# Attention output products of four key tiles at a time, and the last expert's row load ahead of a signal

**Profile.** How to read it: one execution, slowest core, us unless ns; L and a number is a source line. 1 busy time by engine, 2 the same in 40 slices (tenths; PEclk the granted TensorE clock), 3 DMA queues, 4 the chain that set the end, 5 groups by cost and what they waited for, 6 DMA issues and landing times. The chain is left out here.

```text
span 945.7 us, 17499 instructions
## 1 busy us (share of the span) xinstructions
PE 874.0 (92%) x5629; PEld 666.7 (70%) x5629; DVE 573.6 (61%) x1071; ACT 388.6 (41%) x621; POOL 475.1 (50%) x383
## 2 busy tenths in 40 slices
PE   4998999999999899999999998989999999999960
PEld 3565667777775445666666645649999999999950
DVE  5336666767761625778778725626678667766214
ACT  0221345445455222455646561305446446545310
POOL 0000467767769220367667667184646656652033
PEclk9999999999999999999999998898999999999975
DMA  9249354435422030223334215731745654572035
GB/s 316 71 159 279 119 161 116 126 99 139 106 76 60 6 71 19 57 66 74 88 67 92 59 38 206 251 133 48 255 130 201 223 197 151 205 253 66 17 118 154
DMA packets 63065, 119.93 MB, mean 127 GB/s; under 512 B 13688, under 2 KB 46968, under 8 KB 62992
## 3 DMA queue, kind: packets, MB, share of 16 engines
q1 hardware_dynamic: 54416, 104.24, 36.6%
q10 hardware_dynamic: 6528, 8.49, 2.8%
q0 software_dynamic: 2048, 6.29, 2.1%
HBM read 66.82 MB, written 22.81 MB: 95 GB/s over the span
## 5 line engine op out<-in xcount | busy, mean ns | idle before, releaser
L1058 DVE TENSOR_REDUCE mhalf<-ps 128x1 f32<-128x512 f32 x384 | 243.8, 681 | 96.4 <-PE ps L741 92.6
L1294 ACT ACTIVATE prob<-ps 128x1024 f32<-128x1024 f32 x192 | 190.4, 1026 | 201.1 <-PE ps L762 97.2
L615 POOL TENSOR_TENSOR qf<-qf,prob 128x1024 f32<-128x1024 f32 x79 | 188.3, 2384 | 16.2 <-POOL qf L615 8.2
L741 PE MATMUL ps<-km,qm 96*128 96x512 f32 x384 | 144.0, 452 | 7.2 <-DVE mhalf L1058 6.0
L752 PE MATMUL ps<-qa,ka 97*128 97x512 f32 x384 | 145.9, 423 | 1.6 <-issue 1.3
L741 PEld LDWEIGHTS ps<-km,qm 96*128 96x128 f32 x384 | 112.9, 321 | 30.3 <-DVE mhalf L1058 13.2
L947 PE MATMUL ps<-w_hi,h 128*128 128x384 f32 x384 | 115.3, 341 | 0.6 <-DVE h L1214 0.6
L762 PE MATMUL ps<-prob,va 128*32 128x256 f32 x1536 | 107.5, 385 | 0.0
L676 POOL TENSOR_TENSOR w_lo<-w_raw,w_hi 128x384 fp32r<-128x384 f32 x96 | 104.5, 1117 | 0.0
L672 POOL CAST w_hi<-w_raw 128x384 fp32r<-128x384 f32 x96 | 51.4, 575 | 102.2 <-DMA w_raw<-in_w 102.2
L752 PEld LDWEIGHTS ps<-qa,ka 97*128 97x128 f32 x384 | 69.1, 190 | 47.2 <-ACT prob L1294 27.1
(11 more groups left out here) (152 smaller groups left out, 1341.0 us busy)
## 6 DMA issues: line engine op xcount, KB each, us to landing
w_raw<-in_w SPq DMA_DIRECT2D x48, 768.0 KB, 7.2
qa<-parts SPq DMA_DIRECT2D x72, 128.0 KB, 2.4
ka<-parts SPq DMA_DIRECT2D x72, 128.0 KB, 2.4
qb<-heads SPq DMA_DIRECT2D x12, 512.0 KB, 3.6
xs<-xs SPq DMA_DIRECT2D x9, 576.0 KB, 4.7
heads<-r_hi SPq DMA_DIRECT2D x6, 512.0 KB, 4.6
heads<-r_lo SPq DMA_DIRECT2D x6, 512.0 KB, 4.9
qm<-parts SPq DMA_DIRECT2D x24, 128.0 KB, 2.3
```

The source lines that it names most:

```text
L615: pool.tensor_tensor(acc[b], acc[b], prob[:, n % NP, :], ALU.add).then_inc(a_ok[L], 1)
L741: mm(ps[:, MAX_BANK[i], :], qm[b][0:kr, qt:N:TT], km[b][0:kr, half * HALF:(half + 1) * HALF], start=True, stop=True).then_inc(sm_ok[L], 1)
L1058: v.tensor_reduce(mhalf[:, b, qt, half:half + 1], ps[:, MAX_BANK[i], :], AX.X, ALU.max).then_inc(mx_ok[L], 1)
L1294: act.activation(prob[:, s % NP, :], ps[:, 3 + 2 * (s % 2):5 + 2 * (s % 2), :].rearrange("p a b -> p (a b)"), ACT.Exp).then_inc(p_ok[L], 1)
```

**Timings so far.**

| what | value |
|---|---|
| profiled execution, its span | 947.58 us, 945.7 us |
| busy: TensorE, VectorE, ScalarE, GpSimd | 92%, 61%, 41%, 50% |
| one head in the first attention stage (from the group at 244.13 us to that at 261.57) | 17.44 us |
| one head in the second attention stage (430.31 to 445.32 us) | 15.01 us |
| maxima by VectorE, line 1058 | 384, mean 681 ns, 243.8 us |
| first gather of `low`, first gather of `ys` | 906.09 us, 929.53 us |

**Task.**

```python
x = x + _L0_conv_ref(_gn(x), L0_conv_qkv_w, ...)      # softmax(q k^T * scale + rel_h + rel_w) v, projected
t = _to_tokens(x)
t = t + _L1_attn_ref(_ln_t(t), L1_attn_w_qkv, ...)    # softmax(q k^T / sqrt(384)) v, projected
# _L1_ffn_ref: softmax gate, two best experts, their weights scaled to a sum of 1
for e in range(8):
    h = relu(xr @ w1[e].T + b1[e])
    out = out + tok_w[:, e:e+1] * (h @ w2[e].T + b2[e])
```

**Patch.** The output products of key tiles 0 to 3 come after the scores of tiles 4 and 5, and those of tiles 4 to 7 after the scores of tiles 0 and 1 of the next head. The buffer of a tile comes from a table that alternates between two heads, and each exponential waits for the tile that used its buffer last. In the last expert, the row load is queued before the wait and the signal for the gathers of `low`.

```diff
+BUFFER = ((0, 1, 2, 3, 4, 5, 0, 1), (2, 3, 0, 1, 4, 5, 2, 3))
+LAST_IN = tuple(tuple(next((d, n) for d, n in [(0, n) for n in range(s - 1, -1, -1)] + [(1, n) for n in range(TT - 1, -1, -1)]
+                           if BUFFER[(b - d) % 2][n] == BUFFER[b][s]) for s in range(TT)) for b in range(2))
...
                     load_x(sp.snap(n + 1), row)
+                if e == NE - 1:
+
+                    sp.wait_ge(y_st, begin * 64 + 128)
+                    sp.sem_inc(low_all, 1)
...
-                if e == NE - 2:
-
-                    sp.wait_ge(y_st, end * 64 + 128)
-                    sp.sem_inc(low_all, 1)
...
-                    last = quarters(0, va[b][:, s, :], prob[:, s % NP, :], s == 0, s == TT - 1)
+                    last = quarters(0, va[b][:, s, :], prob[:, BUFFER[b][s], :], s == 0, s == TT - 1)
...
-                        if pair > 0:
-                            for s in (2 * pair - 2, 2 * pair - 1):
+                        if pair == 2:
+                            for s in range(TT // 2):
                                 out_product(h, b, s, adds)
-                        elif not first:
-                            for s in (TT - 2, TT - 1):
+                        elif pair == 0 and not first:
+                            for s in range(TT // 2, TT):
                                 out_product(h - 1, 1 - b, s, ADDS[L])
                             sums(h - 1, 1 - b, ADDS[L])
...
-                for s in (TT - 2, TT - 1):
+                for s in range(TT // 2, TT):
                     out_product(NH - 1, 1, s, ADDS_LAST)
...
-                        if s >= NP or not first:
-                            last_h, last_s = (h, s - NP) if s >= NP else (h - 1, max(n for n in range(TT) if n % NP == s))
+                        back, last_s = LAST_IN[b][s]
+                        if back == 0 or not first:
+                            last_h = h - back
                             act.wait_ge(pv_ok[L], TT * last_h + last_s + 1)
```

More of the change, by code:

```diff
@@ L610, in add_tiles @@
                         if n == 1:
-                            pool.tensor_tensor(acc[b], prob[:, 0, :], prob[:, 1, :], ALU.add).then_inc(a_ok[L], 1)
+                            pool.tensor_tensor(acc[b], prob[:, BUFFER[b][0], :], prob[:, BUFFER[b][1], :], ALU.add).then_inc(a_ok[L], 1)
                         else:
@@ L614, in add_tiles @@
                             pool.sem_inc(pool_in, 1)
-                            pool.tensor_tensor(acc[b], acc[b], prob[:, n % NP, :], ALU.add).then_inc(a_ok[L], 1)
+                            pool.tensor_tensor(acc[b], acc[b], prob[:, BUFFER[b][n], :], ALU.add).then_inc(a_ok[L], 1)
                     if not first:
@@ L770, in out_product @@
                         pe.wait_ge(va_ok[L], h + 1)
-                    last = quarters(0, va[b][:, s, :], prob[:, s % NP, :], s == 0, s == TT - 1)
+                    last = quarters(0, va[b][:, s, :], prob[:, BUFFER[b][s], :], s == 0, s == TT - 1)
                     if s > adds:
-                        last = quarters(1, ones[:, 0:HD], prob[:, s % NP, :], False, False)
+                        last = quarters(1, ones[:, 0:HD], prob[:, BUFFER[b][s], :], False, False)
                     last.then_inc(pv_ok[L], 1)
@@ L1293, in head @@
                                 act.wait_ge(a_ok[L], ADDS[L] * last_h + max(last_s, 1))
-                        act.activation(prob[:, s % NP, :], ps[:, 3 + 2 * (s % 2):5 + 2 * (s % 2), :].rearrange("p a b -> p (a b)"),
+                        act.activation(prob[:, BUFFER[b][s], :], ps[:, 3 + 2 * (s % 2):5 + 2 * (s % 2), :].rearrange("p a b -> p (a b)"),
                                        ACT.Exp).then_inc(p_ok[L], 1)
```

**Outcome.** Slower: a run takes 0.57% more time than it did.

The kernel after takes 954.14 us (median of 18 runs, 953.14 to 957.21) against 948.04 us before; the ratio is 1.0057 with a 95% interval of 1.004 to 1.0075. It is slower by about 6 us where 11 had been forecast.

| part, by starts of TensorE's matmuls (us) | before | after | difference |
|---|---|---|---|
| span's start to the first scores (line 754, now 759) | 104.3 | 106.5 | +2.2 |
| heads of the first stage, first to last of that line | 200.5 | 202.9 | +2.4 |
| second stage, last matmul of queries and keys to first of the projection | 201.5 | 215.6 | +14.1 |
| its projection, first to last matmul | 26.6 | 23.7 | -2.9 |
| last first-layer matmul to the span's end | 42.45 | 32.65 | -9.8 |

The account below looks back on a forecast made before the run. It took TensorE and VectorE, passing three PSUM banks of maxima, to bound both attention stages. 947.7 + 20 (second stage) + 3 (first) - 10 (tail) made about 960 us; predicted were 959 us, range 942 to 970.

Parts of the forecast that it names:

- The saving on entries into groups: TensorE, both attention stages: two product groups fewer save 0.7 us a head, some 16 us over 24 heads.
- The rows named for it: TensorE's timeline before: the 16-matmul group holds it 1.00 us, an eight 0.43, the score pair behind some 0.1 longer.
- VectorE as the limit of the second stage: Second attention stage: VectorE needs about 12 us per head; eight maxima in a row meet three banks, long groups follow.
- the term of +20 us for that stage: Second attention stage: 17.0 us a head instead of 15.0, about ten full heads, short last heads included.
- the stepping: Walking through one head with the profiled durations and 0.3 us handover: 17.0 us in the second stage, 17.8 in the first.
- Its 0.3 us from VectorE's end to the next matmul: Attention stages: the delay assumed between VectorE's end and TensorE's next matmul when estimating a head, 0.3 us.
- The first stage: First attention stage: 17.8 us a head instead of 17.4, about ten full heads, +3 us.
- The tail: Kernel's end: the 9.31 us wait for rows and about 1 us of slow matmuls go; about 10 us gained.
- the first gathers end early enough: Tail: the first gathers were taken to end early enough that about 10 us reach the end.

**Why the prediction was partly right: the direction held, the size did not.**

The forecast was 959 us, 11 us slower, with the greatest chance on slower by over 1%; measured were 954.14 us, 6 us slower, which is within 1%.

**The main cause.** The kernel is 6 us slower because grouping the output products four key tiles at a time costs 19 us, where the moved row load gains 10 and the rest of the change some 3 that are not clear of noise: the changed kernel takes 954.14 us, and 935.02 us with the products in pairs and all else kept. It costs because VectorE's maxima and TensorE share three PSUM banks. With each reduction shortened from 512 to 256 columns, from 675 to 417 ns, the cost disappears (919.0 us in groups of four key tiles, 921.74 us in pairs). TensorE now makes eight matmuls of maxima between two groups and waits for VectorE in the middle (0.86 and 0.44 us in one head), then spends 3.59 us in one product group, behind which VectorE has emptied the banks and idled 3.44 us instead of 2.13. In all, the banks held TensorE some 0.9 us in a head of the second stage before and 2.9 us after: a head was 15.01 and is 16.42 us, and the same work without bank waits takes 14.15 us in pairs and 13.49 us in groups of four, by the kernels with shortened reductions (13.49 is 14.14 less 0.65 us of waits that stay there). Of the 2.1 us more, the saving on entries gives back 0.65, which leaves the 1.41 us measured. The Trainium skill, "Perfetto Trace Analysis", section "Optimization Strategy", says of this sign that a gap that repeats on an engine that ought to be saturated can mean too little SBUF or PSUM for the next tile. Here the trace agrees: TensorE, busy 92% of the span, waits for a bank 18 times from 400 to 550 us, 10.5 us in all. That more banks would end it was not shown. Nor was the order of the banks tried, which the change left alone: bank 2 takes four of a head's 16 maxima, banks 0 and 1 six each.

**The saving on entries into groups: right.** The forecast put it at 0.7 us a head for two groups fewer. With each reduction shortened, a head of the first stage measured 16.80 us in groups of four key tiles against 17.44 in pairs, 0.64 us. The rows named for it make less, 0.24 us a group (1.00 less twice 0.43, and 0.1 behind it); the rest lies ahead of a group, where a pair of maxima that waits for no bank holds TensorE 0.58 us instead of 0.49. The Trainium skill, "TensorEngine Tiling (Array Packing)", section "Key Properties", states that changing the tiling mode drains TensorE; the product groups use 32 columns and their neighbours 128, and the 0.64 us for two groups is what this trace shows of such changes, along with whatever else an entry costs.

**VectorE as the limit of the second stage: right in kind, too large.** The step that failed is the term of +20 us for that stage, 17.0 us a head instead of 15.0, ten heads. Measured were 16.42 us a head where it had been 15.01, and the heads of the stage grew by 14.1 us, from 201.5 to 215.6. Beside its own saving of 0.7 us the forecast had thus 2.7 us a head of new waits for banks, and there were 2.1. The product groups had the lengths forecast (1.9 and 3.5 us, measured 1.86 and 3.59). Too large was VectorE's work, for which a reciprocal was counted at its length: 0.62 us a maximum and 0.54 us a reciprocal are 16 x 0.62 + 4 x 0.54 = 12.1 us. By starts a reciprocal holds VectorE only 0.46 us, and a head less its idle time leaves 16.42 - 3.44 - 1.24 = 11.74 us. That accounts for 0.34 of the 0.58 us a head. The other 0.24 are idle time of VectorE, 4.9 us a head by the forecast and 4.68 measured; which part of the stepping made it too long stays open. Its 0.3 us from VectorE's end to the next matmul stand in no row: a matmul that waits starts 0.05 us after the reduction (439.18 to 439.23 us) and then holds TensorE 0.47 us instead of 0.24.

**The first stage: right.** +3 us were forecast, 17.8 us a head instead of 17.4; measured were +2.4 us and 17.70 to 17.81 us a head. There the longer scores (four matmuls a key tile instead of two) leave VectorE more time: without bank waits a head would take 16.80 us, so that new waits of about 1 us meet the saved 0.64.

**The tail: right in size, with one step missed.** 10 us were forecast, from a wait of 9.31 us for rows and about 1 us of slow matmuls. With the row load alone moved, the kernel took 938.38 us beside 949.25 us of the kernel before in the same runs. With the full change 9.8 us went of the way from the last first-layer matmul to the end. That the first gathers end early enough did not hold. The last rows were stored 14.76 us after the last first-layer matmul instead of 25.99, 11.2 us sooner, but GpSimd was still gathering the first rows: the first gather of the last rows started 1.58 us after their stores had landed, instead of 0.29. So the gathers took 1.3 us back, and that the rest came to 10 us is in part luck.

**Not in the sum.** The terms add up to 960.7 us; no reason is given for the 959 us forecast. TensorE's granted clock was lower in a stretch ahead of the first scores, 1.7 us of the 2.2 us by which they began later, and higher in the second projection, which took 23.7 instead of 26.6 us. Together these took about 1 us off; no run sought their cause.

**What to carry to other kernels.**

A change that saves one engine's switches by making its runs longer has to be set against the ring that couples it to another engine: count how many items the longer run makes, how many the ring holds, and how long the other engine will then sit behind the longest block. Where two engines hand banks to each other, each can wait for the other in turn, so that busy shares do not show the limit (here TensorE 92% and VectorE 61% before, 92% and 60% after); the repeated wait in both timelines does. For such a step-through, take an engine's cost per instruction from the distance of starts, not from lengths, and measure a mixed change by its halves: here one half gained 10 us and the other lost 16.

**What had not been expected of the hardware.**

TensorE's granted clock dipped at different places in kernels that are alike there. In the profile after, six matmuls of the values ahead of the first scores took 804 ns each on average, against 485 ns before, and the clock was 0.62 from 101 to 105.5 us, where before it was 1.00. It was 0.65 there in the kernel with the reciprocals moved and 1.00 in the four others. In the second projection it was the other way. The windows view of the kernel before (after the times come busy time and count of each engine, then the clock, the DMA share and GB/s):

```profile
577.00:591.00 14.00, 12.43 (x48) 8.62 (x49) 8.24 (x21) 2.69 (x8) 13.38 (x18) 0.76 0.36 146
```

The same view of the kernel after, ahead of the first scores and in the projection:

```profile
101.00:105.50 4.50, 4.22 (x8) 2.52 (x9) 1.51 (x3) 0.00 (x0) 0.00 (x0) 0.62 0.48 118
...
595.50:606.50 11.00, 9.05 (x45) 6.36 (x46) 7.76 (x21) 2.69 (x8) 11.00 (x16) 1.00 0.47 194
```

Means of 0.62 and 0.76 say that part of the stretch ran at 1.2 GHz and the rest at 2.4; 1.00 is 2.4 GHz throughout. Six projection matmuls in a row took 4.19 us in the slow stretch and 2.18 in the fast one. In both kernels TensorE had waited alike just before, 1.62 us for a reduction at the first place, and 1.29 us for the normalisation and 1.52 us for ScalarE at the second, so that these waits alone don't decide it; what does, stays open. A difference of 2 or 3 us between two single traces can come from this.

The seventh of the eight first gathers took 4.28 us where the others took about 0.95. GpSimd's timeline after the change:

```profile
928.51 0.95 POOL L701 DMA_INDIRECT gy<-low,where_i  x1 [0.30 <-issue]
929.76 4.28 POOL L701 DMA_INDIRECT gy<-low,where_i  x1 [0.30 <-issue]
934.35 0.94 POOL L701 DMA_INDIRECT gy<-low,where_i  x1 [0.31 <-issue]
935.59 0.95 POOL L701 DMA_INDIRECT gy<-ys,where_i  x1 [0.30 <-issue]
```

All six kernels with the row load moved show such a one (4.39 us with the row load alone), and the kernel before, whose gathers of `low` were over before the last rows were stored, does not. In all six it starts about half a microsecond before the first of the four last stores of `ys` is issued, and ends 0.02 to 0.03 us after the last of them has landed (934.04 and 934.01 us here). That the stores hold it is not shown, as no run parted the two. It puts off the gathers of the last rows by the 1.3 us named above.
